# The second feed-forward product of a transformer block as plain fp32 matmuls instead of three fp32r ones

### What is the reference?

```
x = x + tanh(g_xattn[0]) * cross_attention(layernorm(x), ctx)   # x, ctx: 64 x 128 x 256, 8 heads of 16
# feed-forward part, on layernorm(x), width 256, hidden width 1024
h = square(relu(einsum('bsd,fd->bsf', x, W_fc)))
y = einsum('bsf,df->bsd', h, W_proj)
def step(mem, _):                    # 5 steps; the output counts the spikes
    reset = spike_fn(mem - 1.0)
    mem_new = 0.9 * mem + y - reset * 1.0
    return (mem_new, spike_fn(mem_new - 1.0))
spikes = sum over the 5 steps / 5
x = x + tanh(g_ffn[0]) * spikes
```

### What was edited?

The low and high parts of the squared values are no longer made. ScalarE writes the square as float32 straight into the buffer that TensorE reads; each block is one matmul of float32 operands. The weight of the second product is kept as float32 as it was loaded, in a buffer of its own, and its split on VectorE at the start is gone. The buffers of relu and of the loaded weight are no longer shared. The table SCHEDULE has other slots for nearly all steps.

```diff
@@ -124,21 +102,21 @@
 
 SLOTS = 64
 SCHEDULE = {
-    "q": [6], "k": [5], "v": [17],
-    "max": [9, 12, 18, 24, 28, 33, 39, 48, 52, 54, 54, 57, 58, 61, 62, 65], "turn_max": [66],
-    "score": [12, 15, 18, 18, 26, 28, 37, 51, 52, 56, 63, 64, 67, 67, 70, 71],
-    "v_product": [41, 66, 72, 80], "wo": [67], "turn": [40], "fc": [52, 53, 56, 60],
-    "proj": [61, 68, 69, 75, 84, 85, 95, 104], "q_out": [3], "k_out": [1], "part1": [13],
-    "part2": [36], "v_out": [10], "ctx_high": [39], "xn_high": [60],
-    "exp": [8, 8, 10, 10, 11, 14, 25, 29, 34, 48, 55, 55, 59, 60, 67, 70], "u_out": [58, 73],
-    "attn": [63], "xh": [17], "relu": [41, 41, 45, 52], "square": [41, 44, 51, 64],
-    "high": [43, 48, 63, 69], "y_out": [28], "ctx_low": [46], "rs1": [24], "scaled": [9],
-    "rope": [24], "rest1": [24], "part3": [25], "gated": [60], "x2": [72], "rs2": [19],
-    "low": [39, 39, 71, 77], "stats1": [25], "norm1": [55], "xn_low": [56], "turned": [4, 6],
-    "take_max": [6, 7, 7, 8, 8, 14, 16, 27, 28, 34, 37, 46, 49, 52, 53, 54], "max_parts": [56],
-    "recip": [23], "stats2": [4], "norm2": [12], "xl": [19], "count": [26, 27, 31, 44, 46, 60],
-    "load_x": [5], "load_ctx": [10], "load_residual": [16], "stack": [60, 68], "stack_max": [61],
-    "move_sums": [12], "move_v": [22], "put_sums": [40], "spread_sums": [44], "store": [63],
+    "q": [8], "k": [9], "v": [13],
+    "max": [13, 13, 15, 15, 24, 32, 36, 39, 40, 47, 47, 52, 55, 58, 60, 62], "turn_max": [64],
+    "score": [13, 13, 14, 18, 22, 35, 37, 41, 44, 44, 53, 55, 58, 58, 64, 66],
+    "v_product": [28, 48, 75, 75], "wo": [62], "turn": [21], "fc": [38, 41, 53, 57],
+    "proj": [60, 66, 76, 76, 76, 77, 79, 88], "q_out": [14], "k_out": [16], "part1": [28],
+    "part2": [41], "v_out": [24], "ctx_high": [63], "xn_high": [62],
+    "exp": [19, 22, 24, 24, 27, 28, 32, 34, 35, 36, 47, 50, 56, 59, 65, 73], "u_out": [44, 81],
+    "attn": [64], "xh": [26], "relu": [33, 35, 54, 56], "square": [44, 48, 63, 82], "y_out": [33],
+    "ctx_low": [56], "rs1": [28], "scaled": [7], "rope": [16], "rest1": [19], "part3": [33],
+    "gated": [39], "x2": [58], "rs2": [15], "stats1": [37], "norm1": [63], "xn_low": [68],
+    "turned": [6, 16], "take_max": [13, 14, 21, 27, 28, 37, 37, 42, 45, 56, 56, 61, 63, 63, 65, 65],
+    "max_parts": [69], "recip": [32], "stats2": [12], "norm2": [15], "xl": [34],
+    "count": [38, 44, 49, 57, 58, 62], "load_x": [10], "load_ctx": [53], "load_residual": [60],
+    "stack": [75, 83], "stack_max": [76], "move_sums": [26], "move_v": [52], "put_sums": [40],
+    "spread_sums": [54], "store": [63],
 }
 
 
@@ -176,7 +154,7 @@
         wv_sb, wo_sb = sb("wv_sb", [C, C]), sb("wo_sb", [C, C])
         eye_sb = sb("eye_sb", [128, 128])
         wfc_hi, wfc_lo = sb("wfc_hi", [128, 2, FF], F32R), sb("wfc_lo", [128, 2, FF], F32R)
-        wproj_hi, wproj_lo = (sb(n, [128, FF // 128, T], F32R) for n in ("wproj_hi", "wproj_lo"))
+        wproj_sb = sb("wproj_sb", [128, FF // 128, T])
         cos_sb, sin_sb = sb("cos_sb", [H * ROT, T]), sb("sin_sb", [H * ROT, T])
         bq_sb, bk_sb, bv_sb, bo_sb = (sb(n, [C, 1]) for n in ("bq_sb", "bk_sb", "bv_sb", "bo_sb"))
         gates = sb("gates", [128, 2])
@@ -215,11 +193,8 @@
         attn = sb("attn", [128, W])
         xn2 = sb("xn2", [128, NB, T])
         xh, xl = two("xh", [128, 2, NB * C], F32R), two("xl", [128, 2, NB * C], F32R)
-        hidden = sb("hidden", [128, 8, NB * C])
-        relu, hid = [hidden[:, 0:2, :], hidden[:, 2:4, :]], [hidden[:, 4:6, :], hidden[:, 6:8, :]]
-
-        wproj_sb = hidden[:, :, 0:T]
-        hid_hi, hid_lo = (sb(n, [128, FCH, 2, NB * C], F32R) for n in ("hid_hi", "hid_lo"))
+        relu = two("relu", [128, 2, NB * C])
+        hid = sb("hid", [128, FCH, 2, NB * C])
         y_sb = sb("y_sb", [128, W])
         cnt = two("cnt", [128, W])
 
@@ -254,8 +229,8 @@
         on_done, wo_mm, attn_out, x2_done = (
             sem(n) for n in ("on_done", "wo_mm", "attn_out", "x2_done"))
         xt_mm, xh_done, xl_done = sem("xt_mm"), sem("xh_done"), sem("xl_done")
-        fc_mm, relu_done, hid_done, hi_done, lo_done, proj_mm, y_out = (
-            sem(n) for n in ("fc_mm", "relu_done", "hid_done", "hi_done", "lo_done", "proj_mm", "y_out"))
+        fc_mm, relu_done, hid_done, proj_mm, y_out = (
+            sem(n) for n in ("fc_mm", "relu_done", "hid_done", "proj_mm", "y_out"))
         count_step, fo_done = sem("count_step"), sem("fo_done")
         stored = [sem("stored0"), sem("stored1")]
 
@@ -325,7 +300,7 @@
                     for dst, src in ((cos_sb, cos), (sin_sb, sin), (wv_sb, wv), (wo_sb, wo), (eye_sb, eye)):
                         sp.dma_start(dst[:, :], src).then_inc(s_w, 16)
                     sp.dma_start(wfc_sb, wfc.rearrange("(n p) f -> p n f", p=128)).then_inc(s_ffn, 16)
-                    sp.dma_start(wproj_sb, wproj.rearrange("(n p) f -> p n f", p=128)).then_inc(s_ffn, 16)
+                    sp.dma_start(wproj_sb[:, :, :], wproj.rearrange("(n p) f -> p n f", p=128)).then_inc(s_ffn, 16)
 
             def stack_parts(u, b):
 
@@ -417,12 +392,6 @@
                 nc.gpsimd.tensor_tensor(rs[:, :], ve[:, :], minus_half[:, :], ALU.pow
                                         ).then_inc(rs_done, 1)
 
-            def low_half(u, f):
-                wait(pool, hi_done, u.count(FCH, f + 1))
-                wait(pool, proj_mm, u.count(FCH, f + 1 - FCH))
-                nc.gpsimd.tensor_tensor(hid_lo[:, f, :, :], hid[f % 2],
-                                        hid_hi[:, f, :, :].bitcast(F32), ALU.subtract).then_inc(lo_done, 1)
-
             def body(at):
                 for s in range(SLOTS):
                     if (u := due(at, s, 2, "scaled")) and not vector_splits(u):
@@ -440,9 +409,6 @@
                                                 ).then_inc(ca_lo_done, 1)
                     if u := due(at, s, 3, "rs1"):
                         inverse_deviation(u, mv1, ve1, rs1, mv1_done, ve1_done, rs1_done, xn_done)
-                    for f in range(FCH):
-                        if u := due(at, s, -2, "low", f):
-                            low_half(u, f)
                     if u := due(at, s, -1, "gated"):
                         wait(pool, oc_in, u.count(64, 64))
                         wait(pool, rec_in, u.count(64, 64))
@@ -481,20 +447,14 @@
                 wait(act, fc_mm, u.count(FCH, f + 1))
                 wait(act, hid_done, u.count(FCH, f - 1))
                 nc.scalar.activation(
-                    relu[f % 2], (gb, ga, gb, ga)[f][:, :].rearrange("p (n c) -> p n c", n=2),
+                    relu[f % 2][:, :, :], (gb, ga, gb, ga)[f][:, :].rearrange("p (n c) -> p n c", n=2),
                     ACT.Relu).then_inc(relu_done, 1)
 
             def square(u, f):
                 wait(act, relu_done, u.count(FCH, f + 1))
-                wait(act, lo_done, u.count(FCH, f - 1))
-                nc.scalar.activation(hid[f % 2], relu[f % 2], ACT.Square
+                wait(act, proj_mm, u.count(FCH, f + 1 - FCH))
+                nc.scalar.activation(hid[:, f, :, :], relu[f % 2][:, :, :], ACT.Square
                                      ).then_inc(hid_done, 1)
-
-            def high_half(u, f):
-                wait(act, hid_done, u.count(FCH, f + 1))
-                wait(act, proj_mm, u.count(FCH, f + 1 - FCH))
-                nc.scalar.activation(hid_hi[:, f, :, :], hid[f % 2], ACT.Copy
-                                     ).then_inc(hi_done, 1)
 
             def body(at):
                 for s in range(SLOTS):
@@ -552,8 +512,6 @@
                             rectify(u, f)
                         if u := due(at, s, -2, "square", f):
                             square(u, f)
-                        if u := due(at, s, -2, "high", f):
-                            high_half(u, f)
                     if u := due(at, s, -1, "attn"):
                         wait(act, wo_mm, u.count(1, 1))
                         wait(act, x2_done, u.count(1, 0))
@@ -611,7 +569,6 @@
                 if i == -1:
                     split(wfc_sb, wfc_hi, wfc_lo, 0)
                 if i == 0:
-                    split(wproj_sb, wproj_hi, wproj_lo, 1)
                     dve.wait_ge(s_gscaled, 2)
 
             def split(raw, hi, lo, n):
@@ -759,7 +716,8 @@
                 if i == -1:
                     pe.wait_ge(s_const, 4)
                 if i == 1:
-                    pe.wait_ge(s_split, 4)
+                    pe.wait_ge(s_split, 2)
+                    pe.wait_ge(s_ffn, 32)
                     pe.wait_ge(s_gscaled, 2)
 
             def wait_peeled(u, sem, value):
@@ -898,16 +856,14 @@
 
             def second_product(u, f, half):
                 if half == 0:
-                    wait(pe, lo_done, u.count(FCH, f + 1))
+                    wait(pe, hid_done, u.count(FCH, f + 1))
                     if f == 0:
                         wait(pe, y_out, u.count(1, 0))
                 for b in range(NB):
```

(10 more changed lines are left out.)

### What did one profiled run look like?

One profiled execution on the slowest core, in us unless ns is written; L12 is line 12 of the kernel. 1 busy time (PEld: TensorE's weight loads), 2 busy tenths in 40 slices (PEclk: granted clock), 3 DMA queues, 4 the chain that ended last, 5 costly groups with the idle time before them and its releaser, 6 DMA issues.

```text
span 1009.0 us, 22160 instructions
## 1 busy us (share of the span) xinstructions
PE 899.0 (89%) x7874; PEld 693.5 (69%) x7874; DVE 823.0 (82%) x1453; ACT 721.9 (72%) x1283; POOL 709.2 (70%) x486
## 2 busy tenths in 40 slices
PE   1567899999999999999999999999999999999986
PEld 0233577777777777777777777777777777777776
DVE  5788678888988888888888888988888889887624
ACT  1245677877777778777877787778777877776763
POOL 4455677777787777778777777787777777873353
PEclk9998899999999999999999999999999999999998
DMA  4668877666766766667677766776776567656120
GB/s 143 83 96 112 116 116 116 100 112 103 127 115 110 118 107 105 112 106 127 111 111 119 109 101 109 114 123 110 113 124 94 109 101 127 119 87 100 45 51 21
DMA packets 168540, 106.52 MB, mean 106 GB/s; under 512 B 25584, under 2 KB 159984, under 8 KB 168432
## 3 DMA queue, kind: packets, MB, share of 16 engines
q1 hardware_dynamic: 168432, 105.12, 63.4%
HBM read 36.11 MB, written 8.91 MB: 45 GB/s over the span
## 4 chain that ended last, share of the span: by engine, by line
DVE 29%; PE 27%; DMA 15%; SPq 10%; issue 9%; POOL 6%; ACT 5%; ACTq 0%; DVEq 0%; POOLq 0%
DVE cnt L653 12%; DMA stack<-parts 10%; DVE mx L692 10%; SPq L337 7%; PE y_bank L907 5%; PE u_bank L869 5%; PE score L854 5%; PE max L842 3%; PE ga L810 2%; DMA stack<-mparts 2%; POOL qk L296 2%; POOL hid_lo L423 2%; DVE st L626 2%; PE ga L777 2%; PE gb L777 2%
## 5 line engine op out<-in xcount | busy, mean ns | idle before, releaser
L568 ACT ACTIVATE probs<-score 128x512 f32<-128x512 f32 x512 | 289.7, 594 | 104.4 <-PE score L854 104.4
L692 DVE TENSOR_REDUCE mx<-max 128x2 f32<-128x512 f32 x512 | 331.4, 681 | 35.6 <-PE max L842 34.0
L423 POOL TENSOR_TENSOR hid_lo<-hidden,hid_hi 128x512 fp32r<-128x512 f32 x128 | 201.9, 1578 | 157.3 <-ACT hid_hi L496 156.7
L842 PE MATMUL max<-stack 96*128 96x256 bf16 x1024 | 198.5, 282 | 35.9 <-DVE mx L692 25.5
L854 PE MATMUL score<-stack 99*128 99x256 bf16 x1024 | 177.2, 276 | 3.6 <-DMA stack<-mparts 3.1
L907 PE MATMUL y_bank<-wproj_hi,hid_hi 128*128 128x256 f32 x512 | 168.7, 329 | 0.0
L705 DVE TENSOR_TENSOR turned<-qk,sin_sb 32x1024 f32<-32x1024 f32 x64 | 95.2, 1488 | 70.1 <-ACT qk L514 69.0
L842 PEld LDWEIGHTS max<-stack 96*128 96x128 bf16 x1024 | 74.9, 99 | 102.3 <-DVE mx L692 53.4
L653 DVE SCALAR_TENSOR_TENSOR cnt<-y_sb,cnt 128x512 f32<-128x512 f32 x128 | 143.0, 1117 | 0.5
L907 PE MATMUL y_bank<-wproj_hi,hid_lo 128*128 128x256 f32 x512 | 142.9, 279 | 0.0
L907 PE MATMUL y_bank<-wproj_lo,hid_hi 128*128 128x256 f32 x512 | 142.6, 279 | 0.0
(11 more groups left out here) (92 smaller groups left out, 1929.9 us busy)
## 6 DMA issues: line engine op xcount, KB each, us to landing
stack<-parts SPq DMA_DIRECT2D x384, 128.0 KB, 4.8
xa<-in_x SPq DMA_DIRECT2D x32, 256.0 KB, 6.0
ca<-in_ctx SPq DMA_DIRECT2D x32, 256.0 KB, 5.8
xr<-in_x SPq DMA_DIRECT2D x32, 256.0 KB, 3.0
oc<-usb SPq DMA_DIRECT2D x128, 64.0 KB, 2.4
rec<-scratch SPq DMA_DIRECT2D x128, 64.0 KB, 2.2
out<-fo SPq DMA_DIRECT2D x32, 256.0 KB, 2.3
sums<-usb SPq DMA_DIRECT2D x128, 4.0 KB, 4.0
```

The lines of the kernel that those rows point to most:

```text
L423: nc.gpsimd.tensor_tensor(hid_lo[:, f, :, :], hid[f % 2], hid_hi[:, f, :, :].bitcast(F32), ALU.subtract).then_inc(lo_done, 1)
L568: nc.scalar.activation(probs[:, n % 8, :, :], score_bank[n % 2][:, :].rearrange("p (n t) -> p n t", n=2), ACT.Exp, scale=1.0 / D ** 0.5).t ...
L692: nc.vector.tensor_reduce(mx[u.par][:, :, n // H, n % H], max_bank[n % 2][:, :].rearrange("p (n t) -> p n t", n=2), AX.X, ALU.max, negate= ...
L842: last = nc.tensor.matmul(max_bank[n % 2][:, half * T:(half + 1) * T], q[0:KROWS, half * 128:half * 128 + 128], k[0:KROWS, :], start=True, ...
```

### How long did it take before?

| | |
|---|---|
| time, median of 3 runs | 1010.38 us (1009.14 to 1012.38) |
| profiled execution: its own time, and its span | 1010.83 us, 1009.0 us |
| mean granted TensorE clock | 0.992 |
| PE busy (TensorE matmul) | 899.0 us, 89% |
| DVE busy (VectorE) | 823.0 us, 82% |
| ACT busy (ScalarE) | 721.9 us, 72% |
| POOL busy (GpSimd) | 709.2 us, 70% |
| the low parts on GpSimd (line 423) | 128 subtractions, 201.9 us, 1578 ns each |
| the high parts on ScalarE (line 496) | 128 copies, 80.3 us, 627 ns each |
| second product on TensorE (line 907) | 3 x 512 matmuls, 168.7 + 142.9 + 142.6 us |
| spike counts on VectorE (line 653) | 128 operations, 143.0 us, 1117 ns each |

### Did it help?

The kernel now needs 3.8% more time.

The changed kernel takes 1048.24 us (median of 4 runs, 1046.19 to 1052.13) against 1009.99 us before: a ratio of 1.0379, 95% interval 1.0344 to 1.0415, 38 us slower.

A forecast was written before the change was run, and what follows sets the result against it. The prediction took TensorE's own work to bound the kernel, at 29.10 us per unit. From 1010.4 us, it added 45 us for longer products and took off 19 us of waiting, giving 1036 us, range 1008 to 1058 us.

The forecast's parts named there:

- TensorE sets the pace: Where the change acts, TensorE bounds the kernel: a unit every 29.10 us, with only 1.65 us of visible waiting in it.
- The price of a plain block: On TensorE, a plain fp32 block takes 0.43 to 0.55 us, low end expected, against 0.35 us for three fp32r products.
- The step from that price to the total: 16 blocks per unit on TensorE add some 1.4 us, 45 us over 32 units; 19 us less waiting comes off.
- A quieter GpSimd makes VectorE's counts faster: VectorE's additions run faster and answer TensorE sooner, taking 0.6 us of waiting off each unit, 19 us in all.
- What was only hinted at: The new order puts the stacked operands' transfers closer ahead of their first reader; a possible added wait, without a size.
- The removed work off the path: One ScalarE copy (80.3 us in all) and one GpSimd subtraction (201.9 us) are at most times not on TensorE's path.

### Why the time fell in the predicted range and the sum behind it did not hold

The prediction said 1036 us with a range of 1008 to 1058 us; the kernel took 1048.24 us. The direction and the range held, the account behind them only in part. That the time came so near is luck: of the 26 us that were forecast all were put on the products and what goes with them, which cost 10, and the new order, which cost 29, had no price.

**Main cause.** The new order of the steps costs most: 28.8 of the 38 us. With the changed products in the old order the kernel took 1019.48 us, 1.0098 (1.0083 to 1.0113) of the time before. In the new order VectorE reaches the reciprocal of the softmax sums before the sums have landed. The loop is this: VectorE splits the row maxima into three parts; these go out in three transfers of one queue, then six transfers of the stack that holds the operand of the scores (for the second batch entry), then the sums; when the sums have landed VectorE takes their reciprocal and works on to the next parts. It goes round in 30.2 us where its rows were read, and the mean period is 30.40 us against 28.97 before. In the kernel before the sums stand in the queue behind the same transfers and three more, VectorE takes the reciprocal 15.4 us after the parts, and then needs 13.6 us to the next parts. In the changed kernel it is 12.2 and 18.2 us: the way through the queue is shorter, but the new order put 4.6 us more of VectorE's work behind the reciprocal, and the sums are not there when VectorE is. With only the reciprocal moved behind some other work on VectorE the kernel took 1035.83 us, so 12.4 us of the 28.8 are shown to hang on that place. What makes the other 16 us is open. Putting the old order in for the transfers alone (1137.48 us) or for TensorE and ScalarE alone (1146.27 us) made it much slower and did not tell. The order's price was measured with plain products only.

**"TensorE sets the pace" failed.** The prediction read it from TensorE's small idle time, 1.65 us of 29.1 per unit. In the changed kernel with a single fp32r product per block TensorE had 2.9 us less to do per unit, and the kernel took 1053.46 us instead of 1048.24. In the kernel before, a fourth fp32r product put 1.73 us per unit onto TensorE and only 0.58 us onto the period (1031.49 us). The engine was nearly full and still not what set the period alone.

**The price of a plain block was right.** A block is one product of 128x128 hidden values by 128x256 weights. It was taken as 0.43 us, half of the 0.86 us of a plain product with 512 columns, and measured as 0.87 us for two. By the Trainium skill, "FP8 and Floating Point Precision", section Matmul Precision, a true fp32 product takes four passes through the array, high and low of each operand against each other. The trace comes near it: 0.43 us against 0.117 us for one fp32r product is 3.7 times. So one plain product replaces three products at more than the cost of three, and 16 blocks cost 16 x (0.433 - 0.35) = 1.3 us per unit; TensorE's busy time rose by 1.16 us in the old order and by 0.98 us in the new one.

**The step from that price to the total was mis-sized.** The prediction put 1.4 us per unit, 45 us over 32 units, onto the total (by its own prices 16 x 0.43 - 5.6 = 1.3 us, 41 us) and let waiting take back 19, which leaves 26. In the old order TensorE's waiting fell by 0.85 us per unit, from 1.62 to 0.77, and not by 0.6, and its work grew by less than 1.4 us, so 10 us were left. With the plain matmul in place and the high and low parts still made and waited for, in the old order, it was 13 us (1022.59 us).

**"A quieter GpSimd makes VectorE's counts faster" failed.** The prediction took 19 us back for it. GpSimd lost 182 us of work, and the spike counts went from 1117 to 1064 ns each, 7 us over 128 of them. In the old order, with plain products, they took 1152 ns without the low parts on GpSimd and 1163 ns with them. The traces show why: what matters is which GpSimd operation runs beside a count, not how busy GpSimd is on average. In the kernel before, between 250 and 700 us, the 30 counts that lay mostly beside a low part took 0.93 us on average, and the 16 that lay mostly beside the operation that makes the last parts of the queries and keys (128x1024 elements) 2.07 us. With the low parts gone and the old order kept, 15 counts lay beside the gated product on GpSimd (128x512 elements) and took 1.37 us. The timelines of VectorE and of GpSimd in the changed kernel show two counts, 0.6 us of work each while GpSimd is idle, stretched to 3.34 us together while GpSimd works on 128x1024 elements:

```profile
580.08 3.34 DVE L610 SCALAR_TENSOR_TENSOR cnt<-y_sb,cnt 128x512 f32<-128x512 f32 x2
```

```profile
580.72 2.15 POOL L281 TENSOR_TENSOR parts<-qk,parts 128x1024 bf16<-128x1024 f32 x1 [3.32 <-DMA rec<-scratch]
```

The Trainium skill, "GPSIMD Engine Reference", section 1. Specifications, says that GpSimd's SBUF interfaces are shared with VectorE and that instructions of VectorE with two SBUF inputs contend. By that rule these counts are such instructions, and the trace agrees: the second of the two ends at 583.42 us (580.08 + 3.34), behind the end of that operation of GpSimd at 582.87 us (580.72 + 2.15).

**What was only hinted at was the main thing.** The prediction named the new order as something that could add a wait, gave it no price, and looked at the stack's transfers ahead of their first reader. Their place ahead of the softmax sums in the queue is the same in both kernels. What changed can be read from the slots of VectorE's program: from the reciprocal to the parts of the maxima it is slot 23 to 56 before and 32 to 69 after, and the durations of what lies between add up to the longer half of the loop.

**The removed work off the path** was called right: with plain products in the old order, 80 us of ScalarE and 202 us of GpSimd gone gave 3 us.

### What carries over to other kernels?

An engine that is busy for 94% of a period (TensorE before, 27.35 of 28.97 us) need not be what sets it. Before pricing a change by that engine's work, follow the chain of waits once round from an operation to the same operation of the next unit; where it runs through a queue of transfers and a program of fixed order, its length is a floor that no lighter matmul outside it lowers. Add up both halves, the way through the queue and the engine's own work from the landing back to the queue: here the first became 3 us shorter and the second 4.6 us longer. A plain fp32 product costs more than three fp32r ones of the same shape (0.43 against 0.35 us with 256 columns), so in time it can pay only if the splitting it saves is on the path. And when a change carries a new order with it, price the two apart: here the products cost 10 us and the order 29 us, and moving a single step of an order alone cost 57 us in one run and gained 12 in another.

### What did the runs show of the hardware that was not expected?

- The granted clock from 250 to 700 us was 1.00 in the changed kernel, where TensorE was busy 93% of that stretch, and 0.95 with one product per block, where it was busy 83%. The two levels are 1.2 and 2.4 GHz, so a mean of 0.95 means that the lower one was granted for some of the time once TensorE waited more. The share alone does not tell: with the transfers alone in the old order TensorE was busy 90% of the stretch at 0.92, with TensorE's and ScalarE's order alone 88% at 0.99. With one product per block its busy time fell by 2.9 us per unit where the removed work alone, at 2.4 GHz, was 16 x (0.433 - 0.117) = 5.1 us; how much of this gap is the clock and how much is the modelled ends of pipelined matmuls was not tried.
- An operation on GpSimd of 2.15 us stretched a count on VectorE that takes 0.6 us alone until past its end, and in the chain of waits such a count shows as a piece of 2.4 to 2.5 us marked as waiting for nothing. In the same way the last part of the maxima, 16x256 elements on VectorE, took 1.41 us beside a GpSimd addition of 128x512 elements and 0.41 us in the kernel before, where none ran beside it. Both lie in the stretch of VectorE's work that grew. Moving them apart was not tried.
